# Two graph layers on one core: the self branch worked off inside the scatter loop, the partial tables cleared in the setup

**Profiler page.** How to read it: one execution, slowest core, us unless ns; L and a number is a source line. 1 busy time by engine, 2 the same in 40 slices (tenths; PEclk the granted TensorE clock), 3 DMA queues, 4 the chain that set the end, 5 groups by cost and what they waited for, 6 DMA issues and landing times. The chain is left out here.

```text
span 5746.0 us, 82071 instructions
## 1 busy us (share of the span) xinstructions
PE 3588.2 (62%) x18371; PEld 2948.6 (51%) x18371; DVE 2695.9 (47%) x10964; ACT 2375.2 (41%) x8686; POOL 4180.7 (73%) x3377
## 2 busy tenths in 40 slices
PE   4555554544545545555545365788888888888871
PEld 2343333333333333333333243788888888888871
DVE  4465555555555555555555256333333333333338
ACT  1122222222222222222222121788888888888860
POOL 1278888888888888888888633677777777777753
PEclk7576767676776666766677566777777777777775
DMA  7466666666666666666666664333333333333323
GB/s 146 148 117 112 107 109 112 106 109 111 105 112 109 107 112 106 110 112 104 112 110 100 103 150 118 90 80 82 80 80 82 80 82 81 80 82 80 80 73 119
DMA packets 741388, 588.36 MB, mean 102 GB/s; under 512 B 336171, under 2 KB 603120, under 8 KB 738271
## 3 DMA queue, kind: packets, MB, share of 16 engines
q0 software_dynamic: 286576, 224.93, 28.6%
q1 hardware_dynamic: 446426, 330.44, 20.6%
q10 hardware_dynamic: 8342, 32.53, 1.4%
HBM read 374.80 MB, written 212.76 MB: 102 GB/s over the span
## 5 line engine op out<-in xcount | busy, mean ns | idle before, releaser
L720 POOL DMA_INDIRECT sums_scratch<-vals,to_i x1568 | 2445.3, 1559 | 512.0 <-issue 373.0
L1000 POOL DMA_INDIRECT fg<-f_scratch,src_e x1568 | 1479.9, 944 | 501.3 <-issue 477.2
L666 PE MATMUL ps_n<-same,hot 128*40 128x128 f32 x3136 | 699.0, 417 | 1403.6 <-issue 1402.0
L1053 ACT ACTIVATE hot<-raw,e_s 128x40 f32<-128x40 f32 x6272 | 1392.2, 313 | 343.6 <-DVE raw L1076 291.5
L666 PEld LDWEIGHTS ps_n<-same,hot 128*40 128x40 f32 x3136 | 560.3, 185 | 1507.1 <-issue 1444.8
L694 ACT COPY near<-ps_n 40x512 f32<-40x512 f32 x196 | 113.3, 578 | 1904.8 <-PE ps_n L666 1904.8
L1029 PE MATMUL ps_eu<-hot,prod 128*128 128x120 f32 x3136 | 885.2, 376 | 0.0
L1027 PEld LDWEIGHTS ps_eu<-hot,prod 128*128 128x128 f32 x3136 | 620.0, 243 | 298.6 <-DVE prod L1083 223.7
L1027 PE MATMUL ps_eu<-hot,prod 128*128 128x40 f32 x3136 | 617.6, 288 | 240.7 <-DVE prod L1083 240.4
L1082 DVE TENSOR_TENSOR prod<-ps_ew,fg 128x256 f32<-128x256 f32 x392 | 164.2, 419 | 1227.5 <-DMA fg<-f_scratch,src_e 1227.5
L633 DVE TENSOR_TENSOR to_i<-away,srcf 128x8 int32<-128x8 f32 x196 | 33.1, 169 | 1300.1 <-POOLq L70 1299.9
(11 more groups left out here) (194 smaller groups left out, 3719.4 us busy)
## 6 DMA issues: line engine op xcount, KB each, us to landing
srow_s<-in_src SPq DMA_DIRECT2D x196, 512.0 KB
e_s<-in_edge_attr SPq DMA_DIRECT2D x196, 256.0 KB, 3.7
hid_scratch<-hid SPq DMA_DIRECT2D x196, 256.0 KB, 3.4
hid_e<-hid_scratch SPq DMA_DIRECT2D x196, 256.0 KB
sums_scratch<-zeros ACTq DMA_DIRECT2D x24, 1056.0 KB, 4.0
sums_scratch<-vals,to_i POOLq DMA_INDIRECT x1568, 3.4
fg<-f_scratch,src_e POOLq DMA_INDIRECT x1568
t_in<-sums_scratch POOLq DMA_DIRECT2D x72, 256.0 KB, 5.6
```

Source lines behind the costliest of these rows:

```text
L666: last = pe.matmul(ps_n[t // TH][:, t % TH, :], hot[:, k, t, :], same[:, k, t, :], start=True, stop=True)
L720: pool.indirect_dma_start(out=sums_d[i], out_offset=bass.IndirectOffsetOnAxis(ap=to_i[:, j, t:t + 1], axis=0), in_=vals[:, j, t, :], in_of ...
L1000: pool.indirect_dma_start(out=fg[:, j, t, :], out_offset=None, in_=f_d, in_offset=bass.IndirectOffsetOnAxis(ap=src_s[:, j, t:t + 1], axis= ...
L1053: last = act.activation(hot[:, k, t, c, :], raw[:, k, t, :], ACT.Copy, scale=e4_s[:, j, t, c:c + 1])
```

**Timings so far.**

| | us |
|---|---|
| median of 3 runs (5750.17 to 5753.81) | 5753.22 |
| the profiled execution: its time / its span | 5747.65 / 5746.0 |

**Computes.**

```python
def branch(x, W, b, scale, offset):               # one half of scale and offset each
    h = relu(x @ W.T + b)
    return (h - mean(h)) * scale * rsqrt(var(h) + 1e-9) + offset
feat_neigh = segment_sum(edge_weight[:, None] * x[dst], src, N)
x = layernorm(x + branch(x, W_self, ...) + branch(feat_neigh, W_neigh, ...))
# the second layer gathers by src, weights by a small network on edge_attr_64, and sums by dst
```

**Change tried.** The self stage is taken out. Its work is done in 49 half blocks of 256 rows, one for every four groups of the scatter loop: the rows of `x` are loaded in the third group of a turn, TensorE transposes and ScalarE copies in the fourth, the product, statistics and result follow in the next turn. The two additions that GpSimd did are done by VectorE; GpSimd's loop body is as it was. The stores that clear the tables are issued by ScalarE's queue in the setup, behind the weight loads, and GpSimd waits for all of them ahead of its first scatter.

```diff
 # setup
+                    act.wait_ge(z_set, 1)
+                    for z in range(ZSPLIT):                      # 6
+                        for i in range(NTAB):                    # 4
+                            act.dma_start(sums_d[i].rearrange("(p r) d -> p (r d)", p=P)[:, z * ZPART:(z + 1) * ZPART],
+                                          zeros[:, :]).then_inc(z_st, 16)
...
 # the whole self stage (s1) removed; scatter stage, SyncE
+                                if j == 2:
+                                    done(sp, s_xT, q, 1)
+                                    done(sp, s_keep, q, 1)
+                                    sp.dma_start(x_in[...], self_rows(a["x"], self_used(q), q)).then_inc(x_ld, 16)
+                            if j == 3 and live_self(q - 2):
+                                done(sp, s_res, q - 2)
+                                sp.dma_start(self_rows(base_d, self_used(q - 2), q - 2), res[...]).then_inc(res_st, 16)
 # scatter stage, VectorE
+                        def self_statistics(b):
+                            done(dve, s_relu, b)
+                            for c in range(HC):
+                                last = dve.bn_stats(st6[:, c, :], h[:, c, :])
...
+                        def self_result(b):
+                            done(dve, s_sd, b)
+                            dve.reciprocal(r0[:, :], sd[:, :]).then_inc(s_rs, 1)
...
+                            dve.tensor_tensor(hn[:, :, :], hn[:, :, :], x_keep[:, :, :], ALU.add).then_inc(s_add, 1)
...
+                            dve.tensor_tensor(res[:, :, :], hn[:, :, :], offs[:, None, :].to_broadcast([NP, HC, D]),
+                                              ALU.add).then_inc(s_res, 1)
+                        def body(s, q, j):
+                            if live_sg(s):
+                                edge_part(s, q, j)
+                            if j == 1 and live_self(q - 1):
+                                self_statistics(q - 1)
+                            if j == 2 and live_self(q - 1):
+                                self_result(q - 1)
 # scatter stage, ScalarE (TensorE has its transposes and products at j == 3 and j == 0 likewise)
+                            if j == 3 and live_self(q):
+                                act.copy(x_keep[:, :, :], x_in[:, :, :]).then_inc(s_keep, 1)
+                                act.copy(xT[:, :, :], ps_self[:, 0, :, 0:NP]).then_inc(s_xT, 1)
+                            if j == 0 and live_self(q - 1):
+                                act.activation(h[:, :, :], ps_self[0:NP, 1, :, :], ACT.Relu).then_inc(s_relu, 1)
+                            if j == 1 and live_self(q - 1):
+                                act.activation(sd[:, :], var[:, :], ACT.Sqrt).then_inc(s_sd, 1)
 # scatter stage, GpSimd
+                        pool.wait_ge(z_st, 16 * NTAB * ZSPLIT)
```

More of the change, by code:

```diff
@@ L47 @@
 NTAB = 4
+ZSPLIT = 6
 NPAD = 99 * P
 UN = 4
+HC = 2
+HB = NP * HC
+NHB = -(-N // HB)
+HLAST = (N - (NHB - 1) * HB) // HC
 def sweep(eng, body, first, last, lo, hi):
@@ L104, in bank @@
             return scope.enter_context(nc.psum_tensor(name, shape, F32))
-        base_d = nc.dram_tensor("base_scratch", (NPADB, D), F32, kind="Internal").ap()
+        base_d = nc.dram_tensor("base_scratch", (N, D), F32, kind="Internal").ap()
         f_d = nc.dram_tensor("f_scratch", (NPADB, D), F32, kind="Internal").ap()
         xs_d = nc.dram_tensor("xs_scratch", (NPADB, 2 * D), F32, kind="Internal").ap()
-        passed, cleared = sem("passed"), sem("cleared")
+        passed, cleared, z_st = sem("passed"), sem("cleared"), sem("sums_zeroed")
         sums_d = [nc.dram_tensor(f"sums_scratch{i}", (NPAD, D), F32, kind="Internal").ap() for i in range(NTAB)]
@@ L134, in graph_layers @@
         attr_s = sb("attr_s", [NP, NB * CB])
-        ZPART = NPAD * D // P // (24 // UN)
+        ZPART = NPAD * D // P // ZSPLIT
+        assert ZPART * ZSPLIT * P == NPAD * D
         early = ctx.enter_context(ExitStack())
+        offs = early.enter_context(nc.sbuf_tensor("offs_s", [P, D], F32))
         zeros = early.enter_context(nc.sbuf_tensor("zeros", [P, ZPART], F32))
@@ L172, in graph_layers @@
             ps_s = bank("ps_s", [1, 98], s0)
-            zeroed, idn, idf, attr_z = sem("zeroed"), sem("idn"), sem("idf"), sem("attr_zeroed")
+            zeroed, idn, idf, attr_z, z_set = sem("zeroed"), sem("idn"), sem("idf"), sem("attr_zeroed"), sem("zeros_set")
             dst_in, dst2_in, wts_in, blk_in = sem("dst_in"), sem("dst2_in"), sem("wts_in"), sem("blk_in")
@@ L229, in _ @@
                     pool.memset(attr_r[:, :, :], 0.0).then_inc(attr_z, 1)
+                    pool.memset(zeros[:, :], 0.0).then_inc(z_set, 1)
                     pool.memset(fc1_w[:, :], 0.0).then_inc(zeroed, 1)
@@ L240, in _ @@
                                        base=0, pattern=[[-1, P]], channel_multiplier=1).then_inc(idf, 1)
-                    pool.memset(zeros[:, :], 0.0).then_inc(idf, 1)
                 @block.vector
@@ L297, in _ @@
                     dve.tensor_copy(neigh_wT[:, :], ps_w[:, 1, :])
-                    dve.tensor_copy(vecs[:, :, :], ps_v[:, :, :])
+                    link(dve.tensor_copy(vecs[:, :, :], ps_v[:, :, :]))
+                    dve.tensor_tensor(offs[:, :], vecs[:, 2, :], vecs[:, 3, :], ALU.add)
                     link(dve.tensor_copy(attr[:, :].rearrange("p (b c) -> p c b", c=CB), ps_at[:, :, :]))
@@ L352, in live @@
             return not isinstance(b, int) or 0 <= b < NB
[L354 to L470, removed]
-                            refine(dve, var[:, k, :], r0[:, :], nw, rs[:, :], s_nw, m)
-                            done(dve, s_add, m, 2)
-                            for c in range(CB):
-                                last = dve.tensor_scalar(hn[:, k, c, :], h[:, k, c, :], mv[:, k, c, 0:1], rs[:, c:c + 1],
-                                                         ALU.subtract, ALU.mult)
-                            last.then_inc(s_cen, 1)
-                            done(dve, s_cen, m)
-                            dve.tensor_tensor(hn[:, k, :, :], hn[:, k, :, :],
-                                              vecs[0:NP, 0, None, :].to_broadcast([NP, CB, D]), ALU.mult).then_inc(s_hn, 1)
-                    sweep(dve, body, 0, NB + 2, 4, 24)
-                @block.gpsimd
-                def _(pool):
-                    pool.wait_ge(s_off, 1)
-                    def body(b, q, j):
-                        m, r, i = at(b, q, j, 2)
-                        if live(m):
-                            done(pool, s_hn, m)
-                            uses(pool, res_st[i], r, 16)
-                            pool.tensor_tensor(res[:, i, :, :], hn[:, i % 2, :, :], x_in[:, i, :, :], ALU.add).then_inc(s_add, 1)
-                            done(pool, s_add, m)
-                            pool.tensor_tensor(res[:, i, :, :], res[:, i, :, :],
-                                               offs[:, None, :].to_broadcast([NP, CB, D]), ALU.add).then_inc(s_res, 1)
-                    sweep(pool, body, 0, NB + 2, 4, 24)
@@ L506, in live_sg, with live_self @@
             return not isinstance(s, int) or 0 <= s < NSG
+        def live_self(b):
+            return not isinstance(b, int) or 0 <= b < NHB
+        assert NHB * UN == NSG
         with ExitStack() as s2:
@@ L538, in graph_layers @@
             hid = tmp("hid", [P, UN, TS // 2, P])
+            x_in = tmp("x_in", [NP, HC, D])
+            x_keep = tmp("x_keep", [NP, HC, D])
+            xT = tmp("xT", [P, HC, NP])
+            h = tmp("h_s", [NP, HC, D])
+            hn = tmp("hn_s", [NP, HC, D])
+            res = tmp("res_s", [NP, HC, D])
+            st6 = tmp("st6_s", [NP, HC, 6])
+            mv = tmp("mv_s", [NP, HC, 2])
+            var = tmp("var_s", [NP, HC])
+            sd = tmp("sd_s", [NP, HC])
+            r0 = tmp("r0_s", [NP, HC])
+            nw = tmp("nw_s", [NP, 2, HC])
+            rs = tmp("rs_s", [NP, HC])
+            ps_self = bank("ps_self", [P, 2, HC, P], s2)
             ps_n = [bank(f"ps_n{i}", [W, TH, P], s2) for i in range(2)]
@@ L551, in graph_layers @@
             e_tr, e_eT, e_fc1, e_sig, e_hid = sem("e_tr"), sem("e_eT"), sem("e_fc1"), sem("e_sig"), sem("e_hid")
-            sems0 = ld + xw_ld + added + e64_ld + hid_st + [e_tr, e_eT, e_fc1, e_sig, e_hid] + [n_srcf, n_rel, n_hot, n_same, n_before, n_away, n_away2, n_to, n_psn, n_near,
+            x_ld, res_st = sem("self_x_ld"), sem("self_res_st")
+            s_keep = sem("self_keep")
+            s_tr, s_xT, s_mm, s_relu = sem("self_tr"), sem("self_xT"), sem("self_mm"), sem("self_relu")
+            s_stat, s_var, s_cen, s_hn, s_add, s_sd = (sem("self_stat"), sem("self_var"), sem("self_cen"), sem("self_hn"),
+                                                       sem("self_add"), sem("self_sd"))
+            s_rs, s_nw, s_res = sem("self_rs"), sem("self_nw"), sem("self_res")
```

(90 more changed lines are left out.)

**Predicted.** Until 304 us no scatter runs; then GpSimd's 1568 scatters set the pace. First scatter at 150 gains 154 us, less 6 in the loop: 5753 - 148 = 5605 us, range 5555 to 5650.

**Outcome.** The kernel now needs 2.5% less time.

| | before | after |
|---|---|---|
| median, us | 5752.91 (8 runs, 5749.83 to 5756.48) | 5608.48 (8 runs, 5604.90 to 5610.84) |
| span of the profiled execution, us | 5746.0 | 5603.1 |

The ratio is 0.9748 with a 95% interval of 0.9738 to 0.9759: 144.4 us gained, where 148 were forecast. Of the two profiled spans the difference is 142.9 us, and it can be laid out by stages.

The account below looks back on a forecast made before the run.

Parts of the forecast that it names:

- forecast of 6 us for the loop: Scatter loop: GpSimd gets no new work; 6 us allowed for scatters disturbed by the extra VectorE operations and traffic.
- two cases: Setup: dst held back behind the clearing stores, first scatter near 170 us; or not held back, near 115.
- 150: Start of the scatters: first scatter taken at 150 us, against 304 before the change.
- The first case: Setup: dst held back behind the stores, so setup ends near 140 us and the first scatter comes near 170.
- the clearing itself: Setup: 24 stores of 1056 KB, each landing in 4.0 us, about 96 us, issued near 18 and ending near 114.
- The 29 us: Scatter stage: filling its pipeline, from first load at 274.74 to first scatter at 303.9, takes 29 us.
- 154 were forecast: Ahead of the scatters: first scatter at 150 us in place of 304, 154 us gained.
- The rival: Scatter loop: VectorE's self operations and waits stretch each interval over 0.1 us, 157 us, about 5765 us; slower: chance 0.04.

**Why the prediction came out right, and where its terms missed.**

The prediction said that the change is worth what the first scatter comes earlier, less a few microseconds in the loop. That held: the scatters set the pace (1568 of them, a median of 1543 ns each after and 1542 before), they started at 141.8 us in place of 303.9, and the kernel went from 5752.91 to 5608.48 us, a ratio of 0.9748.

The main cause of the gain is that the self stage, 221 us in which no scatter ran, went under the scatter loop, where VectorE waited for GpSimd and TensorE and ScalarE had idle time (busy for 1491 and 634 of 2955 us there before). VectorE's idle time ahead of `to_i` fell from 1300 to 1127 us, while first to last scatter went from 2922.0 to 2926.7 us. With the self arithmetic taken out of the loop and only its bytes copied, it took 2924.9 us, so the arithmetic costs some 2 us where it now stands, no more than such kernels differ by among themselves. The forecast of 6 us for the loop was of the right size (4.7); the other 2.9 us remained without the arithmetic, and their cause stays open.

The other half of the change costs time. With only the clearing moved into the setup and the self stage kept, the kernel was slower than before by 58.0 us (5807.36 against 5749.32), because the stores hold back the load of `dst`: in the changed kernel it is in at 92.75 us, not at 33.35. In the kernel before, the clearing cost some 4 us at most: without it the self stage was still 219.5 us long in place of 223.7. So moving the self work is worth about 203 us (the ratios 1.0100 and 0.9748 are 0.0352 apart), and the clearing, which lost the self stage as its cover, gives 58 of them back.

The prediction weighed two cases, `dst` held back behind the stores with a first scatter near 170 us, or not held back with one near 115, and took 150 between them. The first case was the true one: with the stores made to wait for `dst`, it was in at 33.22 us again, the first scatter came at 123.9 and the time fell to 5585.52 us. What was mis-sized is the clearing itself. It was put at 96 us, from 24 stores that landed in 4.0 us each; but 4.0 us is one store from issue to landing, and stores in flight together overlap. The 24 x 1056 KB went at about 418 GB/s and took 62 us. The 29 us from the scatter stage's first load to its first scatter held (112.88 to 141.8). So the first scatter came 8 us earlier than the number taken. That 150 was so close is luck: it was chosen between 115 and 170 without a sum, and it came out because the clearing was 34 us shorter than priced. With the case that came true at its own price, 170, the forecast would have been 5625 us.

What the prediction left out is the part behind the scatters, which it took as unchanged. It grew by 14.5 us. The second layer's gathers, whose instructions were not touched, took a median of 952 ns in place of 944, which over 1568 of them is 12.5 us. From the first of them to the last it was 13.3 us more. Padding `base_scratch`, the HBM buffer of the self branch's results, to its old size left the median at 952; so did taking six unused semaphores, meant to give the stage its old semaphore numbers, and so did taking the self arithmetic out of the loop. It was 944 in the two kernels that still have the self stage. Why stays open; where GpSimd's instructions lie in the shorter program was not tried.

So the close number also owes something to misses that cancel: by spans the first scatter gained 162.1 us where 154 were forecast, the loop cost 4.7 where 6 were allowed, and 14.5 were lost where none were expected, 142.9 in all against 148.

The rival, that the added VectorE work stretches every scatter interval by over 0.1 us, did not happen: 4.7 us over 1568 scatters are 3 ns each. (Its price was put at about 5765 us; 157 us on top of the forecast are 5762.)

How the stores hold `dst` back shows in the packets. Alone, `dst` and the setup's other loads came in 51880 small packets within 34 us. Beside the stores' 8448-byte rows, 3168 packets of SyncE's queue moved in 56 us against 3110 of ScalarE's, and `dst` was in 59.4 us later, nearly the 62 us that the stores lasted. The Trainium skill says in "DMA: Bandwidth & Descriptors", section "Queues, rings and completion order", that each transfer engine takes turns between the queues that have work, a packet at a time. The trace agrees: the two queues moved packets about one for one.

**What to carry to other kernels.**

Work on engines that wait for a bottleneck can be nearly free when it is laid under that bottleneck's loop, as the self work was here (4.7 us for a stage of 221); read the room from the idle time that the bottleneck releases. Before moving a transfer out of a stage that hides it, look at which load of the new stage sits on the path: here a load made of tiny pieces all but stood still beside a queue of large stores, and making the stores wait for it gained 20 us. The time of one transfer to landing, times their number, overstated a stream of them here (96 us against 62); take the rate from a stretch in which several were in flight.

**What the runs showed of the hardware that was not expected.**

Stores of 8448 bytes a partition from SBUF into HBM ran at 404 to 432 GB/s in every full slice of the clearing, while one core was at work. The Trainium skill, "DMA: Bandwidth & Descriptors", section "Where 436 GB/s comes from", gives about 358 GB/s per core on the HBM side, half of what a stack has for two cores, and 435 GB/s on the SBUF side, and says that the first one binds transfers between the two. Here the stores ran above the first and below the second, and the measurement decides.

SyncE's second load of `dst`, 4 KB, took 88.95 us to issue, from 1.38 us on, where it had been 29.41 us before. A short transfer behind a slow one stood in the issuing queue until the slow one was nearly in, and SyncE's next load was issued only at 90.37 us.

An indirect gather that was not edited changed its time with the program around it: shortest 940 and median 944 ns before, 947 and 952 after.
